# A wait for GpSimd's row factors in front of two large VectorE subtractions, in the second turn of a fused four-layer kernel

## The diff under test

One wait is added on VectorE in `second`. Behind the statistics of the recurrence's rows, it waits until GpSimd has made the last of the four row factors of that norm (`shift`), and then goes on to the two subtractions for the gate and up weights. Nothing else is changed.

```diff
                 rows = attention_rows(t)
                 dve.wait_ge(sums_free, t.before(SUMS))
                 statistics(t, "W", 1, x2, bn_w, mv_w)
+                dve.wait_ge(shift_done["W"], t.count("W", 2, 1))
                 for name in ("gate", "up"):
                     low_weights(name)
                 dve.wait_ge(scan_set, 1)
```

## The computation

```python
x = x + tanh(g_xattn[0]) * attention(layernorm(x), ctx, ctx, wq, wk, wv, wo)
x = x + tanh(g_ffn[0])   * ternary_ffn(layernorm(x), w1, w3, w2)
x = x + tanh(g_xattn[1]) * wkv_recurrence(w, u, layernorm(x), ctx)   # over the 64 positions
x = x + tanh(g_ffn[1])   * mixture_of_experts(layernorm(x), router, shared, experts)
```

## Where the time went without the edit

| what | before |
|---|---|
| time, median of 3 runs | 734.65 us (732.76 to 736.48) |
| time of the profiled execution | 732.59 us |
| its span | 730.8 us |
| TensorE busy (matmul) | 697.1 us, 95% |
| VectorE busy | 525.6 us, 72% |
| ScalarE busy | 371.6 us, 51% |
| GpSimd busy | 358.9 us, 49% |
| granted TensorE clock, 64.00 to 82.70 us | 0.88 |
| granted TensorE clock, 82.70 to 118.00 us | 0.97 |
| TensorE matmul busy, 64.00 to 82.70 us | 11.21 of 18.70 us |
| TensorE matmul busy, 82.70 to 118.00 us | 32.90 of 35.30 us |

### One profiled run, no edit

One profiled execution on the slowest core, in us unless ns is written; L12 is line 12 of the kernel. 1 busy time (PEld: TensorE's weight loads), 2 busy tenths in 40 slices (PEclk: granted clock), 3 DMA queues, 4 the chain that ended last, 5 costly groups with the idle time before them and its releaser, 6 DMA issues.

```text
span 730.8 us, 13038 instructions
## 1 busy us (share of the span) xinstructions
PE 697.1 (95%) x4548; PEld 596.2 (82%) x4548; DVE 525.6 (72%) x983; ACT 371.6 (51%) x710; POOL 358.9 (49%) x362
## 2 busy tenths in 40 slices
PE   7998699999999999999999999999999999998996
PEld 6887687898878888888878888888878888787785
DVE  3877686784877678784877678885777678798432
ACT  6665425754366545654366535654457544623331
POOL 3014513564538255473538355473637455385354
PEclk9999899999999999999999999999999999999999
DMA  6800000111021011110013011110012010011121
GB/s 230 248 30 1 1 30 1 60 44 26 33 70 63 15 44 59 60 43 14 29 57 87 14 43 57 58 43 14 29 57 85 17 42 30 20 54 44 59 66 50
DMA packets 31875, 37.04 MB, mean 51 GB/s; under 512 B 2958, under 2 KB 23140, under 8 KB 31844
## 3 DMA queue, kind: packets, MB, share of 16 engines
q1 hardware_dynamic: 31844, 36.63, 16.1%
HBM read 32.30 MB, written 4.33 MB: 50 GB/s over the span
## 4 chain that ended last, share of the span: by engine, by line
PE 69%; DVE 7%; POOL 4%; issue 3%; ACT 1%; POOLq 0%; DVEq 0%; ACTq 0%
PE gate_ps L506 18%; PE sums L506 17%; PE up_ps L506 16%; PE transit L506 9%; PE transit L498 3%; POOL hid_l L1214 2%; POOL act_sb L1223 2%; PE transit L595 2%; PE transit L615 2%; PE transit L639 1%; DVE wk L1505 1%; DVE act_sb L1470 1%; ACT hid_h L996 1%; DVE act_sb L1472 1%; PE transit L529 1%
## 5 line engine op out<-in xcount | busy, mean ns | idle before, releaser
L1214 POOL TENSOR_TENSOR hid_l<-act_sb,hid_h 128x512 fp32r<-128x512 f32 x120 | 162.6, 1355 | 181.4 <-ACT hid_h L996 181.3
L1470 DVE SCALAR_TENSOR_TENSOR act_sb<-act_sb,gate_ps 128x512 f32<-128x512 f32 (+1 forms) x128 | 86.4, 675 | 114.7 <-ACT act_sb L978 114.7
L996 ACT ACTIVATE hid_h<-act_sb 128x512 fp32r<-128x512 f32 (+1 forms) x128 | 80.4, 628 | 99.2 <-POOL act_sb L1223 80.6
L1223 POOL TENSOR_TENSOR act_sb<-act_sb,late 128x512 f32<-128x512 f32 x64 | 94.3, 1474 | 56.4 <-DVE act_sb L1472 52.0
L506 PE MATMUL sums<-down_h,hid_h 128*128 128x256 f32 x320 | 91.4, 286 | 3.8 <-POOL hid_l L1214 3.8
L506 PE MATMUL sums<-down_h,hid_l 128*128 128x256 f32 x320 | 90.3, 282 | 0.0
L506 PE MATMUL sums<-down_l,hid_h 128*128 128x256 f32 x320 | 90.3, 282 | 0.0
L1472 DVE TENSOR_TENSOR act_sb<-act_sb,up_ps 128x512 f32<-128x512 f32 x120 | 82.4, 687 | 4.2
L978 ACT ACTIVATE act_sb<-gate_ps 128x512 f32<-128x512 f32 x80 | 47.2, 590 | 72.6 <-PE up_ps L506 61.3
L506 PEld LDWEIGHTS sums<-down_h,hid_h 128*128 128x128 f32 x320 | 60.6, 190 | 8.1 <-issue 4.6
L506 PEld LDWEIGHTS sums<-down_l,hid_h 128*128 128x128 f32 x320 | 60.8, 190 | 2.0
(11 more groups left out here) (209 smaller groups left out, 1716.2 us busy)
## 6 DMA issues: line engine op xcount, KB each, us to landing
late<-combine_rows SPq DMA_DIRECT2D x64, 256.0 KB, 3.2
ctx_tok<-in_ctx SPq DMA_DIRECT2D x8, 512.0 KB, 3.7
xa<-in_x SPq DMA_DIRECT2D x7, 512.0 KB, 3.5
out_x<-late SPq DMA_DIRECT2D x7, 512.0 KB, 3.2
wk<-in_L_ffn_w SPq DMA_DIRECT2D x2, 682.0 KB
down_raw<-in_L_ffn_w_down SPq DMA_DIRECT2D x1, 1024.0 KB, 8.5
gate_raw<-in_L_ffn_w_gate SPq DMA_DIRECT2D x2, 512.0 KB, 7.0
up_raw<-in_L_ffn_w_up SPq DMA_DIRECT2D x2, 512.0 KB, 4.8
```

The source lines that it names most:

```text
L996: nc.scalar.activation(hid_h[0:n, pos], act_sb[0:n, pos], ACT.Copy).then_inc(hid_h_set, 1)
L1214: nc.gpsimd.tensor_tensor(hid_l[:, pos], act_sb[:, pos], hid_h[:, pos].bitcast(F32), ALU.subtract).then_inc(hid_l_set, 1)
L1223: nc.gpsimd.tensor_tensor(act_sb[:, pos], act_sb[:, pos], comb_sb[:, pos], ALU.mult).then_inc(weighted, 1)
L1470: nc.vector.scalar_tensor_tensor(mine, mine, 1.0, gate_ps[pos][0:hidden_rows(chunk)], ALU.add, ALU.mult).then_inc(gated_one, 1)
```

## A guess before measuring

The second turn was taken as bound by a VectorE, GpSimd, ScalarE, TensorE chain, not by TensorE. Scan's 1.4 plus scores' 1.9 us give 3.3; about 3.4 reach the end: 731.2 us from 734.65, range 729.0 to 734.2.

## Measured

Faster: a run takes 0.57% less time than it did.

| what | before | after |
|---|---|---|
| median | 732.62 us (6 runs, 732.12 to 736.48) | 729.24 us (6 runs, 728.47 to 729.62) |
| ratio, 95% interval | | 0.9943 (0.9924 to 0.9962) |
| span of the profiled run | 730.8 us | 727.6 us |
| VectorE idle ahead of its first scan | 5.79 us | 0 |
| granted TensorE clock, 74.00 to 80.39 us | 0.83 | 1.00 |

By the ratio the kernel became 0.57% faster (0.38% to 0.76%); the two medians differ by 3.38 us, which is 0.46%. (The three runs of before that stood ahead of the prediction had a median of 734.65 us; three more were taken with the changed kernel.)

A forecast was written before the change was run, and what follows sets the result against it.

The forecast's parts named there:

- The main cause: Second turn: first two GpSimd row factors take about 0.2 us each, not 2.69 and 2.78; normalisation starts about 5 us earlier.
- VectorE's price: Second turn: subtractions start about 1.8 us later, GpSimd's next two operations (2.49 us) may cut in; scans gain 1.4 to 3.9 us.
- The slack at the scores: VectorE's 1.89 us wait for attention scores is given back, as TensorE is released up to 5 us earlier.
- the sum at the row maxima: Row maxima come 1.4 + 1.9 = 3.3 us earlier if crowded, up to some 5 us if nothing cuts in.
- the likeliest case: Whole kernel within 0.5% of before, chance 0.53; the point forecast was 0.47% below 734.65 us.
- The other side of the prediction: GpSimd's context operations and two weighings get ahead of VectorE: scans about 2 us later, scores' slack not won, 736.6 us.

## Review

### Why the prediction was wrong by a little

**The main cause, and it was foreseen.** In the kernel before, GpSimd's row factors stood on the chain that sets the second turn's end, and its variance and minus-mean operations, 128x4 and 0.20 us long, were each held by one of VectorE's two 128x2560 subtractions, for 2.69 and 2.78 us. With the wait they take 0.20 us, the last factor (`shift`) is made 2.05 us after the statistics in place of 7.12, and the row maxima (VectorE's first step on the attention scores) come 3.96 us earlier; the kernel went to 0.9943 of its time (0.9924 to 0.9962). With the normalised rows held back until the subtractions were done, and all else as in the changed kernel, the gain was gone (ratio 1.0047). With the wait put between the subtractions only the first operation was held (2.69 us, then 0.20), and the turn gained 2.04 us.

The Trainium skill, "SBUF — State Buffer", section "Who interferes with whom", says that VectorE and GpSimd share a pair of ports as an exclusive lock, that a VectorE instruction with two inputs in SBUF contends with a GpSimd one that reads SBUF, and that issue order decides who blocks, for a whole instruction. The traces agree: a 0.20 us operation took 2.69 us behind a 2.79 us subtraction, and a subtraction took 3.88 us where a context operation had started 0.08 us ahead of it.

**VectorE's price, foreseen.** The prediction had the subtractions start 1.8 us later, and the scan 1.4 to 3.9 us earlier, depending on whether GpSimd's next two operations cut in. They started 1.74 us later (73.15 in place of 71.41), and the operations cut in fully: each subtraction took 3.88 us, and the scan came 1.97 us earlier. With the context operations moved ahead of the factors the subtractions took 2.83 and 2.82 us, and the turn gained 2.1 us more (6.05 against before), which puts a price on the crowding.

**The slack at the scores, foreseen.** Ahead of the row maxima VectorE had waited 1.89 us for TensorE's attention scores, and the prediction gave this wait back because TensorE would be released up to 5 us earlier. It came back whole: TensorE turned the keys (transposed the normalised rows) at 75.31 in place of 80.39 us, its scores were done at 86.22 us, and VectorE reached the row maxima only at 87.91.

The prediction did not speak of TensorE's clock, which changed too. The idle time ahead of the turned keys fell from 6.27 to 1.25 us, and the clock stayed at 1.00, the 2.4 GHz level, where in the kernel before it had been granted at 0.59 on average just behind the idle time, part of it at 1.2 GHz. A kernel that kept the clock with filler matmuls, and left the factors held, gained 1.72 us in the turn, because there VectorE waited for TensorE's results, 5.79 us ahead of its scan and 1.89 us ahead of the row maxima. The changed kernel hardly needed it. With the wait between the subtractions the clock fell to 0.50, and the way from the turned keys to the scores took 9.96 us in place of 8.92. So a lost clock would cost the changed kernel some 1.0 us there (an estimate from these two numbers), and it had 1.69 us to spare, from 86.22 to 87.91. No run lowered the clock of the changed kernel by itself.

**The step that failed: the sum at the row maxima.** The prediction took 1.4 us at the scan, for the case in which GpSimd's context operations cut in, and 1.9 us of slack at the scores, 3.3 us together, and let about 3.4 us reach the end. At the row maxima 3.96 us was measured, which is 1.97 + 1.89 and 0.1 of smaller changes. The term that was too small is the scan's: 1.4 us counted the 2.49 us of the context operations in full, and they lengthened the two subtractions by 2.15 us together (3.88 + 3.88 less 2.79 and 2.82), with a start some 0.05 us earlier than thought and about 0.15 us in overlaps between instructions. The missing 0.6 us is 0.08% of the kernel, the difference between 0.49% and 0.57%: the likeliest case was named as "within 0.5%", and the ratio was 0.57% below. Its interval (0.38% to 0.76%) holds both sides, and the medians alone give 0.46%, so the runs do not settle on which side of the half per cent the change lies.

The time itself, 729.24 us, lies within the range of 729.0 to 734.2; it stands 2.0 us below the 731.2 predicted because the forecast was counted from 734.65 us, and the six runs of before have a median of 732.62. That the medians moved by 3.38 us, as good as the 3.4 forecast, is in part luck: the turn gained 3.96 us, and in the profiled run 0.95 us was missing again at the end, beside a lower clock.

**The other side of the prediction** (GpSimd's context operations and weighings all ahead of VectorE, 736.6 us) did not come: the context operations held VectorE for 2.15 us, and the first weighing, issued at 78.12 us, stood behind the second subtraction.

### What to carry to other kernels

A GpSimd operation of a few columns that shows a length near that of the VectorE instruction beside it, as here 2.69 us beside 2.79 where 0.20 is usual, is likely held and not slow; if it stands on the chain, let VectorE wait for it, though VectorE looks busy. Then look at which GpSimd operations now fall beside the long instruction: moving two that were ready early ahead of the factors gave another 2.1 us. Price both sides up to the next join of engines (here the row maxima), since a slack there comes back only if every engine that joins gets there earlier.

### What was not expected of the hardware

TensorE's clock differed between the profiled runs in places that no edit touched. At 10 to 15 us it was 1.00 in four of them and 0.66 to 0.67 in three. In these three a load of context rows had landed later (TensorE's wait for it ended at 9.83 to 11.00 us in place of 9.29 to 9.67), and the second turn began 1.9 to 3.0 us later. At 670 to 681 us the clock was 1.00 or 0.84 behind equal idle gaps, and 0.95 us of the gain went missing. Both are as large as parts of what was studied, so a small change is better read between two starts of one trace than from the whole time.

Not every VectorE instruction holds GpSimd. In the kernel before, at 101.94 us, VectorE ran two reciprocals (one input each, 3.37 us together), and beside them GpSimd's last two factors kept their 1.00 and 0.20 us; the one of 0.20 us started 1.06 us into them. Just before, beside two VectorE instructions of 0.66 and 0.74 us with two input tensors each, the first two factors took 0.55 and 0.71 us in place of 0.20:

```profile
100.74 0.55 POOL L1191 TENSOR_TENSOR var_a<-mv_a,eps_row 128x4 f32<-128x4 f32 x1 [14.76 <-DVE mv_a L1417]
101.25 0.71 POOL L1192 TENSOR_TENSOR nmean_a<-mv_a,minus_one 128x4 f32<-128x4 f32 x1
101.92 1.00 POOL L1194 TENSOR_TENSOR rstd_a<-var_a,minus_half 128x4 f32<-128x4 f32 x1
103.00 0.20 POOL L1196 TENSOR_TENSOR shift_a<-nmean_a,rstd_a 128x4 f32<-128x4 f32 x1
```
